# Expert and output-projection weights: all loads in the opening instead of one piece per head

## What was changed

All 13 expert pieces and the four output-projection pieces are issued in a row once the first two beta rows have been issued, ahead of the slot loop. `load(n)` keeps only the head's weights and beta. The lists of steps are also written in another form: the first and the last slots, which `run` used to derive from the slot lists by leaving out heads that don't exist, are written out, and the routing steps of the opening stand in them by name; the sequence of compute steps on each engine stays as it was.

```diff
@@ SyncE
             late_loads.append((k.down_w[0:REST, FM - 1, :], down_t[(FM - 1) * P:FALL, :]))
             assert len(late_loads) == EXPERT_LOADS
             wo_by_head = wo.rearrange("(h p) n -> p h n", p=P)
+            for dst, piece in late_loads:
+                sp.dma_start(dst, piece).then_inc(k.weights_loaded, 16)
+            for h in range(0, H, H // WO_LOADS):
+                sp.dma_start(k.wo_s[:, h:h + H // WO_LOADS, :], wo_by_head[:, h:h + H // WO_LOADS, :]
+                             ).then_inc(k.wo_loaded, 16)
 
             def load(n):
                 if n >= 2:
                     load_weights(n)
                     load_beta(n)
-                if 2 <= n < 2 + EXPERT_LOADS:
-                    sp.dma_start(*late_loads[n - 2]).then_inc(k.weights_loaded, 16)
-                if n == H - 1:
-                    for h in range(0, H, H // WO_LOADS):
-                        sp.dma_start(k.wo_s[:, h:h + H // WO_LOADS, :], wo_by_head[:, h:h + H // WO_LOADS, :]
-                                     ).then_inc(k.wo_loaded, 16)
...
-            run(SP_ORDER, (*OPENING, *HEADS), dict(load=load, spread_q=spread_queries, spread_u=spread_inverse))
+            steps = dict(load=load, spread_q=spread_queries, spread_u=spread_inverse)
+            walk(SP_OPENING, steps)
+            run(SP_ORDER, SLOTS, steps)
+            walk(SP_ENDING, steps)
@@ the lists of steps (SyncE's; those of the other engines are written out in the same way)
+SP_OPENING = """
+    load:0 load:1 load:2 spread_u:0 load:3 spread_q:0 spread_u:1 load:4"""
 SP_ORDER = """
     spread_q@0 spread_u@1 load@4"""
+SP_ENDING = """
+    spread_q:12 spread_u:13 spread_q:13 spread_u:14 spread_q:14 spread_u:15 spread_q:15"""
@@
 def run(order, slots, steps):
...
         for step, ahead in order:
-            n = slot + int(ahead)
             name, *which = step.split(".")
-            if n in (range(H, H + TURNS_LEFT) if name.startswith("chunk") else range(H)):
-                steps[name](n, *map(int, which))
+            steps[name](slot + int(ahead), *map(int, which))
+
+
+def walk(order, steps):
+
+    for entry in order.split():
+        step, n = entry.split(":")
+        name, *which = step.split(".")
+        steps[name](int(n), *map(int, which))
```

More of the change, by code:

```diff
@@ L48 @@
 TREE = [sum(KQT * P >> i for i in range(l)) for l in range(LEVELS + 1)]
-PE_ORDER = """
[L53 to L58, removed]
+PE_OPENING = """
+    k_proj.0:0 k_proj.1:0 f_proj:0 logits:0 route_turn:0 q_proj:0 q_sum:0 k_sum:0 v_proj.0:0 v_proj.1:0
+    gate_proj:0 k_proj.0:1 k_proj.1:1 turn_v:0 query_pairs:0 f_proj:1 pairs.0:0 q_proj:1 pairs.1:0 x.1:0
+    pairs.2:0 update.1:0 q_sum:1 x.2:0 pairs.3:0 update.2:0 k_sum:1 pairs.4:0 x.3:0 v_proj.0:1 update.3:0
+    v_proj.1:1 x.4:0 pairs.5:0 update.4:0 x.5:0 pairs.6:0 update.5:0 gate_proj:1 x.6:0 k_proj.0:2 update.6:0
+    turn_kb:0 k_proj.1:2 turn_v:1 err.0:0 query_pairs:1 f_proj:2 state.0:0 pairs.0:1 q_proj:2 rest.1:0 pairs.1:1
+    err.1:0 x.1:1 state.1:0 pairs.2:1 update.1:1 q_sum:2 rest.2:0 x.2:1 pairs.3:1 err.2:0 update.2:1 k_sum:2
+    state.2:0 pairs.4:1 x.3:1 v_proj.0:2 update.3:1 v_proj.1:2 rest.3:0 x.4:1 pairs.5:1 err.3:0 update.4:1
+    out.2:0 out.3:0 x.5:1 pairs.6:1 update.5:1 gate_proj:2 out_sum:0 x.6:1 k_proj.0:3 update.6:1 turn_kb:1
+    k_proj.1:3 turn_v:2 err.0:1 query_pairs:2 f_proj:3"""
@@ new lines @@
+PE_ORDER = """
+    state.0@0 pairs.0@1 q_proj@2 rest.1@0 pairs.1@1 err.1@0 x.1@1 state.1@0 pairs.2@1 update.1@1 q_sum@2
+    rest.2@0 x.2@1 pairs.3@1 err.2@0 update.2@1 k_sum@2 state.2@0 pairs.4@1 x.3@1 v_proj.0@2 update.3@1
+    v_proj.1@2 rest.3@0 x.4@1 pairs.5@1 err.3@0 update.4@1 out.2@0 out.3@0 x.5@1 pairs.6@1 update.5@1
+    gate_proj@2 out_sum@0 x.6@1 k_proj.0@3 update.6@1 turn_kb@1 k_proj.1@3 turn_v@2 err.0@1 query_pairs@2
+    f_proj@3"""
+PE_ENDING = """
+    state.0:12 pairs.0:13 q_proj:14 rest.1:12 pairs.1:13 err.1:12 x.1:13 state.1:12 pairs.2:13 update.1:13
+    q_sum:14 rest.2:12 x.2:13 pairs.3:13 err.2:12 update.2:13 k_sum:14 state.2:12 pairs.4:13 x.3:13 v_proj.0:14
+    update.3:13 v_proj.1:14 rest.3:12 x.4:13 pairs.5:13 err.3:12 update.4:13 out.2:12 out.3:12 x.5:13 pairs.6:13
+    update.5:13 gate_proj:14 out_sum:12 x.6:13 k_proj.0:15 update.6:13 turn_kb:13 k_proj.1:15 turn_v:14 err.0:13
+    query_pairs:14 f_proj:15 state.0:13 pairs.0:14 q_proj:15 rest.1:13 pairs.1:14 err.1:13 x.1:14 state.1:13
+    pairs.2:14 update.1:14 q_sum:15 rest.2:13 x.2:14 pairs.3:14 err.2:13 update.2:14 k_sum:15 state.2:13
+    pairs.4:14 x.3:14 v_proj.0:15 update.3:14 v_proj.1:15 rest.3:13 x.4:14 pairs.5:14 err.3:13 update.4:14
+    out.2:13 out.3:13 x.5:14 pairs.6:14 update.5:14 gate_proj:15 out_sum:13 x.6:14 update.6:14 turn_kb:14
+    turn_v:15 err.0:14 query_pairs:15 state.0:14 pairs.0:15 rest.1:14 pairs.1:15 err.1:14 x.1:15 state.1:14
+    pairs.2:15 update.1:15 rest.2:14 x.2:15 pairs.3:15 err.2:14 update.2:15 state.2:14 pairs.4:15 x.3:15
+    update.3:15 rest.3:14 x.4:15 pairs.5:15 err.3:14 update.4:15 out.2:14 out.3:14 x.5:15 pairs.6:15 update.5:15
+    chunk_gate.1:16 out_sum:14 x.6:15 chunk_gate.2:16 update.6:15 turn_kb:15 err.0:15 chunk_gate.0:16 state.0:15
+    rest.1:15 err.1:15 state.1:15 chunk_up.0:16 rest.2:15 err.2:15 chunk_up.1:16 state.2:15 chunk_up.2:16
+    rest.3:15 chunk_weight.0:16 chunk_weight.1:16 err.3:15 out.2:15 chunk_weight.2:16 out.3:15 chunk_gate.1:17
+    out_sum:15 chunk_gate.2:17 chunk_gate.0:17 chunk_up.0:17 chunk_up.1:17 chunk_up.2:17 chunk_weight.0:17
+    chunk_weight.1:17 chunk_weight.2:17 chunk_gate.1:18 chunk_gate.2:18 chunk_gate.0:18 chunk_up.0:18
+    chunk_up.1:18 chunk_up.2:18 chunk_weight.0:18 chunk_weight.1:18 chunk_weight.2:18"""
@@ new lines @@
+ACT_OPENING = """
+    route_exp:0 route_copy:0 k_square:0 f_abs:0 q_square:0 f_exp:0 f_relu:0 f_square:0 q_norm:0 f_large:0
+    f_log:0 tap.0:0 k_norm:0 decay:0 tap.1:0 tap.2:0 silu_set:0 silu_k:0 silu_q:0 k_square:1 silu_v:0 ln_set:0
+    f_abs:1 q_square:1 keep.1:0 f_exp:1 x.1:0 f_relu:1 keep.2:0 f_square:1 q_norm:1 x.2:0 keep.3:0 f_large:1
+    f_log:1 tap.0:1 keep.4:0 x.3:0 k_norm:1 decay:1 x.4:0 keep.5:0 query_next:0 tap.1:1 x.5:0 tap.2:1 keep_top:0
+    keep_next:0 x.6:0 query_top:0 silu_set:1 silu_k:1 solved:0 kb_tok:0 silu_q:1 err.0:0 k_square:2 silu_v:1
+    ln_set:1 f_abs:2 q_square:2 keep.1:1 err.1:0 f_exp:2 x.1:1 f_relu:2 keep.2:1 f_square:2 q_norm:2 x.2:1
+    keep.3:1 f_large:2 err.2:0 f_log:2 tap.0:2 keep.4:1 x.3:1 k_norm:2 decay:2 x.4:1 keep.5:1 err.3:0
+    query_next:1 tap.1:2 out_square:0 x.5:1 tap.2:2 keep_top:1 keep_next:1 out_norm:0"""
@@ L59 @@
 ACT_ORDER = """
     x.6@0 query_top@0 silu_set@1 silu_k@1 solved@0 kb_tok@0 silu_q@1 err.0@0 k_square@2 silu_v@1 ln_set@1
-    f_abs@2 q_square@2 keep.1@1 err.1@0 f_exp@2 x.1@1 f_relu@2 keep.2@1 f_square@2 q_norm@2 x.2@1
-    keep.3@1 f_large@2 err.2@0 f_log@2 tap.0@2 keep.4@1 x.3@1 k_norm@2 decay@2 chunk_silu@1 x.4@1
-    keep.5@1 err.3@0 query_next@1 tap.1@2 out_square@0 x.5@1 tap.2@2 keep_top@1 keep_next@1 out_norm@0"""
-DVE_ORDER = """
[L65 to L72, removed]
@@ new lines @@
+    f_abs@2 q_square@2 keep.1@1 err.1@0 f_exp@2 x.1@1 f_relu@2 keep.2@1 f_square@2 q_norm@2 x.2@1 keep.3@1
+    f_large@2 err.2@0 f_log@2 tap.0@2 keep.4@1 x.3@1 k_norm@2 decay@2 x.4@1 keep.5@1 err.3@0 query_next@1
+    tap.1@2 out_square@0 x.5@1 tap.2@2 keep_top@1 keep_next@1 out_norm@0"""
+ACT_ENDING = """
+    x.6:12 query_top:12 silu_set:13 silu_k:13 solved:12 kb_tok:12 silu_q:13 err.0:12 k_square:14 silu_v:13
+    ln_set:13 f_abs:14 q_square:14 keep.1:13 err.1:12 f_exp:14 x.1:13 f_relu:14 keep.2:13 f_square:14 q_norm:14
+    x.2:13 keep.3:13 f_large:14 err.2:12 f_log:14 tap.0:14 keep.4:13 x.3:13 k_norm:14 decay:14 x.4:13 keep.5:13
+    err.3:12 query_next:13 tap.1:14 out_square:12 x.5:13 tap.2:14 keep_top:13 keep_next:13 out_norm:12 x.6:13
+    query_top:13 silu_set:14 silu_k:14 solved:13 kb_tok:13 silu_q:14 err.0:13 k_square:15 silu_v:14 ln_set:14
+    f_abs:15 q_square:15 keep.1:14 err.1:13 f_exp:15 x.1:14 f_relu:15 keep.2:14 f_square:15 q_norm:15 x.2:14
+    keep.3:14 f_large:15 err.2:13 f_log:15 tap.0:15 keep.4:14 x.3:14 k_norm:15 decay:15 x.4:14 keep.5:14
+    err.3:13 query_next:14 tap.1:15 out_square:13 x.5:14 tap.2:15 keep_top:14 keep_next:14 out_norm:13 x.6:14
+    query_top:14 silu_set:15 silu_k:15 solved:14 kb_tok:14 silu_q:15 err.0:14 silu_v:15 ln_set:15 keep.1:15
+    err.1:14 x.1:15 keep.2:15 x.2:15 keep.3:15 err.2:14 keep.4:15 x.3:15 x.4:15 keep.5:15 err.3:14 query_next:15
+    out_square:14 x.5:15 keep_top:15 keep_next:15 out_norm:14 x.6:15 query_top:15 solved:15 kb_tok:15 err.0:15
+    err.1:15 err.2:15 chunk_silu:16 err.3:15 out_square:15 out_norm:15 chunk_silu:17 chunk_silu:18"""
@@ new lines @@
+DVE_OPENING = """
+    route_shift:0 route_probs:0 route_rank:0 route_rank:1 route_rank:2 route_rank:3 route_rank:4 route_rank:5
+    route_rank:6 route_rank:7 route_pick:0 series:0 q_norm:0 f_pick:0 conv.0.1:0 conv.0.2:0 conv.0.3:0 k_norm:0
```

(99 more changed lines are left out.)

## The program it belongs to

```python
xn = layernorm(x)                                  # x: 4 x 512 x 256
# attention, 16 heads of 128
q, k, v = silu(conv4(l2norm(xn @ Wq))), silu(conv4(l2norm(xn @ Wk))), silu(conv4(xn @ Wv))
beta = sigmoid(xn @ Wb)
g = -exp(A_log) * softplus(xn @ Wfa @ Wfb + dt_bias)
for t in range(S):                                 # per batch and head
    state = state * exp(g[t])
    err = v[t] - k[t] @ state
    state = state + beta[t] * outer(k[t], err)
    out[t] = scale * q[t] @ state
s = (rmsnorm(out) * rms_scale * sigmoid(xn @ Wga @ Wgb)) @ Wo
# experts: 8 routed (top 2) of width 176, one shared of width 352
y = sum_e w[e] * ((silu(xn @ Wg[e]) * (xn @ Wu[e])) @ Wd[e]) + (silu(xn @ Wsg) * (xn @ Wsu)) @ Wsd
result = x + s * silu(y)
```

## The kernel as it stood

| | before |
|---|---|
| median of 3 runs | 542.94 us (540.17 to 543.18) |
| span of the profiled execution, slowest core | 533.6 us (cores: 516.7 to 533.6) |
| TensorE matmul busy | 476.2 us (89%) |
| VectorE busy | 356.2 us (67%) |
| ScalarE busy | 346.7 us (65%) |
| DMA read from memory | 21.49 MB |
| instruction DMA queue | 76 packets, 1.25 MB |
| granted TensorE clock, mean of a core | 0.894 to 0.938 |
| output-projection pieces, issue to landing | 6.9 us median |

### One profiled run, no edit

The page is one execution under the profiler, slowest core; times in us unless marked ns, Lnnn a source line. Parts: engine busy times, 40 slices in busy tenths (PEclk is TensorE's granted clock), DMA queues, the critical chain, the costliest instruction groups (busy, mean ns, idle before and its releaser), DMA issues. The chain is left out here.

```text
span 533.6 us, 22871 instructions; the slowest of 8 cores (516.7 to 533.6 us)
## 1 busy us (share of the span) xinstructions
PE 476.2 (89%) x9388; PEld 333.0 (62%) x9388; DVE 356.2 (67%) x995; ACT 346.7 (65%) x834; POOL 69.2 (13%) x138
## 2 busy tenths in 40 slices
PE   3566899989999998989998999999979988999897
PEld 2223566656666666666666666666656666676686
DVE  2645568868888886865886889787768886233200
ACT  2185567949797877774977797777767883345100
POOL 2020202020303030302030303020203020000000
PEclk9879569979999998986998899798999998789999
DMA  5213030303031211110312031111150000000000
GB/s 115 65 25 92 4 95 8 101 4 100 6 101 27 77 45 60 44 59 6 103 32 79 9 101 45 36 44 33 45 182 8 4 8 4 10 1 5 20 10 11
DMA packets 25706, 24.34 MB, mean 46 GB/s; under 512 B 14979, under 2 KB 20451, under 8 KB 25603
## 3 DMA queue, kind: packets, MB, share of 16 engines
q1 hardware_dynamic: 25603, 22.87, 15.6%
HBM read 21.49 MB, written 0.29 MB: 41 GB/s over the span
## 5 line engine op out<-in xcount | busy, mean ns | idle before, releaser
L1187 DVE TENSOR_TENSOR KB<-KB,tree 128x256 f32<-128x256 f32 (+1 forms) x112 | 48.9, 437 | 18.1 <-PE pair_p L595 10.9
L445 POOL TENSOR_TENSOR f_fix<-f_series,f_pos 128x512 f32<-128x512 f32 x16 | 20.3, 1269 | 305.9 <-DVE f_series L1125 305.9
L1198 DVE TENSOR_TENSOR KQ<-KQ,tree 128x384 f32<-128x384 f32 x96 | 52.0, 542 | 0.0
L455 POOL TENSOR_TENSOR tree<-tree 128x384 f32<-128x384 f32 (+2 forms) x96 | 43.0, 448 | 50.9 <-ACT tree L885 44.7
L966 ACT ACTIVATE X<-solve_p 128x64 f32<-128x64 f32 (+1 forms) x96 | 24.4, 255 | 30.9 <-PE solve_p L648 28.3
L546 PE MATMUL fv_p<-xnT,weights 128*128 128x512 f32 x64 | 41.6, 739 | 1.4 <-DVE f_series L1125 1.4
L648 PE MATMUL solve_p<-T,pairT 32*32 32x16 f32 x2048 | 32.3, 187 | 8.8 <-issue 8.3
L936 ACT ACTIVATE pairT<-pair_p 128x64 f32<-128x64 f32 x64 | 14.6, 228 | 37.3 <-PE pair_p L595 36.6
L1111 DVE SCALAR_TENSOR_TENSOR acc_k<-proj,par,acc_k 128x511 f32<-128x511 f32 (+2 forms) x48 | 35.9, 749 | 3.7 <-ACT acc_k L836 1.0
L595 PE MATMUL pair_p<-KQ,KB 128*32 128x16 f32 (+1 forms) x2048 | 33.4, 200 | 4.5 <-issue 3.8
L648 PEld LDWEIGHTS solve_p<-T,pairT 32*32 32x32 f32 x2048 | 25.1, 114 | 18.9 <-issue 13.2
(11 more groups left out here) (199 smaller groups left out, 1129.5 us busy)
## 6 DMA issues: line engine op xcount, KB each, us to landing
weights<-in_wh SPq DMA_DIRECT2D x16, 512.0 KB, 3.6
betaT<-beta_scratch SPq DMA_DIRECT2D x16, 256.0 KB, 4.0
wo_s<-in_wo SPq DMA_DIRECT2D x4, 512.0 KB, 6.9
gate_w<-in_gate_t SPq DMA_DIRECT2D x4, 440.0 KB, 4.7
up_w<-in_up_t SPq DMA_DIRECT2D x4, 440.0 KB, 5.4
down_w<-in_down_t SPq DMA_DIRECT2D x3, 512.0 KB, 5.1
AqT<-Aq_blocks SPq DMA_DIRECT2D x64, 8.0 KB, 3.2
V_tok<-in_x SPq DMA_DIRECT2D x1, 512.0 KB, 4.2
```

The lines of the kernel that those rows point to most:

```text
L455: pool.tensor_tensor(decays(n, l + 1).unsqueeze(2), of[:, :, 0:1], of[:, :, 1:2], ALU.mult).then_inc(s.tree_step, 1)
L1187: dve.tensor_tensor(early, early, of[:, 0:last // (2 * L), 1:2].broadcast_to([P, last // (2 * L), L]), ALU.mult).then_inc(s.decay_step, 1)
L1198: dve.tensor_tensor(late, late, of[:, :, 0:1].broadcast_to([P, (KQT * P - first) // (2 * L), L]), ALU.mult).then_inc(s.decay_step, 1)
```

## Forecast, written ahead of the run

The prediction took TensorE, about 97% busy in a steady stretch, to bound the kernel wherever the change acts. It summed -3.4 - 5.5 + 3 = -6 us against 542.9 and predicted 538.0 us, range 532 to 545.

## Measured

Change in run time: -4.5%.

| | before | changed |
|---|---|---|
| median | 543.06 us (540.17 to 544.12, 4 runs) | 517.52 us (515.38 to 519.30, 4 runs) |
| ratio | | 0.9553, 95% interval 0.9499 to 0.9606 |
| span of the profiled execution, slowest core | 533.6 us | 516.0 us |
| the same, mean of 8 cores | 526.8 us | 511.6 us |
| TensorE matmul busy, slowest core | 476.2 us | 459.9 us |

The kernel is 25.5 us faster, about five times the 4.9 us that were forecast. Some timed runs of the experiments had a disturbed die, with a longer time at a lower clock; the medians include them, the intervals and the spans don't. Each compute engine has the same instructions in the same order as before; only SyncE's loads stand elsewhere. So the 16.3 us less of matmul time (the slowest cores are 4 and 5; over all 8 cores the mean falls from 471.0 to 458.5 us) is the same work at another clock.

The account below looks back on a forecast made before the run.

Parts of the forecast that it names:

- the price of a gap: TensorE's "issue" gaps, counted at their length: 3.42 us removed at the output-projection load, 11 x 0.5 = 5.5 us behind heads' loads.
- the output-projection burst: 2 MB load at 387.9 us: moving it removes the 3.42 us TensorE gap right behind it.
- each of eleven heads: Behind some eleven heads' loads, removing a 440 to 512 KB piece shortens the gap by a guessed 0.5 us, 5.5 us together.
- the gaps marked "issue": TensorE's waits on two lines, 19.0 us in 18 gaps, read as instruction fetches queued behind bulk data.
- the cost in the opening: Instruction fetches in the opening queue behind the added 7.5 MB burst: 3 us more for the gap at 47.5 to 51.7 us.
- the queue drained: Opening: 7.5 MB added from about 24 us takes 20.7 us at 363 GB/s, so the queue drains at about 45 to 50 us.
- the gap at 47.5 us: Opening gap at 47.5 to 51.7 us: stays or moves earlier, with 3 us more added for it.
- no data was late: Head 2's weights, issued at 38.4 us, land near 50 us, before first use at 71.1 us.
- The way to slower: VectorE or ScalarE fetches stall the head-0 chain, 24 to 46 us, for 10 us or more; per-head gaps stay; about 549 us.

## Review

### Why the prediction was wrong

**The main cause of the measured outcome.** The 25.5 us come mostly from TensorE's clock, which has two levels, 2.4 and 1.2 GHz; time at the lower one is called half clock here. Before, an expert piece followed each head's beta row directly. TensorE's instructions come in blocks of 16 KB through a DMA queue of their own, and behind such a burst a block came too late: the fetch of one and the same block, compared on all 8 cores, started when TensorE had started 10,554 matmuls and weight loads instead of 10,415, and TensorE stood for 1.70 us on average instead of 0.16 until it had arrived. Behind one such gap, of 1.96 us, the granted clock was 0.51 for 7 us. In the steady stretch of about 400 us between two fixed VectorE instructions, the time at half clock fell from 57.2 to 28.2 us with the change, worth 14.5 us, and the idle time from 25.4 to 18.4 us, worth 7.0; the stretch shrank by 18.6 us. With only the expert pieces put back behind beta the kernel took 534.65 us and was at half clock for 56.3 us again. With only the output-projection pieces put back to head 15 it took 521.30 us. And in a kernel with the change and six pauses of TensorE, 1.3 us each, with no bulk load added, the time at half clock rose from 28.2 to 46.5 us: idle time brings it without bulk traffic.

**The step that failed** was the price of a gap. The prediction counted a gap at its length: 3.42 us for the output-projection burst and 0.5 us for each of eleven heads, 8.9 us together. The gaps were sized fairly: idle time fell by 7.0 us, of which the pieces are 4.4 to 5.1 and the burst 1.9 to 2.6, depending on which of the two is moved first. The clock was not in the sum at all, although the profile before had it: a mean of 0.894 to 0.938 per core is 6 to 11% below full speed, which in a span of 530 us is 33 to 56 us, far more than the 19.0 us of gaps on core 4. The page's clock line has slices at 5 and 6 tenths, and a window right behind a gap shows 0.51. The clock gave 14.5 us in that stretch of the profiled executions, and 19 us by the mean clocks of five executions before and four with the change.

The missing term can be checked against the Trainium skill: "TensorE: Matmul & The Clock Gate", Part 1 on the HAM clock gate, says that TensorE falls to half rate after idle time and comes back after sustained work. The trace agrees in kind, with 0.51 behind a 1.36 us pause that no bulk traffic surrounded. But such short idle time brought it only in part of the cases (28 of 48 pauses), and the text there names longer idle time; the measurement decides.

**Right:** the prediction read the gaps marked "issue" as instruction fetches queued behind bursts of loads. All 69 such gaps of over 1 us in the kernel before (8 cores, from 45 us after the start to 75 us before the end) end 1.2 to 1.6 us after an instruction block has arrived. With the same pieces moved to the middle of the slot, 8.1 us behind beta, the block compared above came as early as with the change (at 10,412), TensorE did not stand for it, and the kernel took 515.01 us, as good as the change itself.

**Right in size, in part by luck:** the cost in the opening, put at 3 us. At 77 us the cores were 3.0 us later on average, with 3.7 us more idle time of TensorE from its first instruction on. Its course was another. The prediction had the queue drained at 45 to 50 us and the gap at 47.5 us staying or moving earlier, with head 2's weights issued at 38.4 us. The timelines of the changed kernel, core 4, show the issues and TensorE:

```profile
40.92 6.98 SPq L493 DMA_DIRECT2D wo_s<-in_wo  x4
48.09 1.07 SPq L441 DMA_DIRECT2D weights<-in_wh  x1
...
50.97 0.43 PE L777 MATMUL solve_p<-X,U 32*32 32x16 f32 x28 [2.57 <-issue]
...
59.93 2.08 PE L645 MATMUL ssq_p<-rnorm_k,ones 128*128 128x512 f32 x2 [5.98 <-issue]
```

and the DMA view of its window from 25 to 57 us:

```profile
DMA packets 5655, 8.80 MB, mean 275 GB/s; under 512 B 328, under 2 KB 4136, under 8 KB 5653
```

The load ran at 275 GB/s and not at 363, SyncE was itself held at its issues (6.98 us for four), head 2's weights were issued at 48.1 instead of 38.4 us, and the traffic ended near 58.5 us. The gap at 47.5 us shrank to 2.57 us and a second one of 5.98 us appeared where the burst drained. Head 2's weights are first used near 73.7 us, so no data was late, as forecast.

**The way to slower** that the prediction named, VectorE or ScalarE stalled for 10 us or more in the opening with the gaps in the heads staying, did not occur: the opening took 3.0 us longer, and the gaps in the heads did shrink.

### What to carry to other kernels

A gap of TensorE is to be priced with the clock behind it: put windows of 5 to 7 us around it and read the granted clock, and compare the mean clock of the core with 1 before anything else is summed. In this kernel, which streams many small TensorE instructions, a bulk load delayed their fetch: an expert piece directly behind beta cost what the same piece 8 us later did not. Loads with a free buffer may go anywhere, so keep them off the back of other loads, and don't judge them by whether their data is in time alone. To see whether a fetch is what TensorE waits for, compare the end of a gap marked "issue" with the packets of the instruction queue.

### What the runs showed of the hardware that was not expected

- Pauses of 1.3 us on average, six in a kernel, with 7.8 GB/s around them in the median, were enough to bring TensorE to 1.2 GHz: 18.3 us more at half clock for 4.8 us more of idle time.
- Every one of the 54 half-clock stretches of before and the 25 of the changed kernel (all 8 cores, 80 us after the start to 75 us before the end) has idle time of TensorE shortly ahead of it, 0.66 us or more; of the other moments at full clock about one in six has. The reverse doesn't hold: on core 4 of the changed kernel a gap of 1.5 us at 231 us was followed by none. Total idle time doesn't decide it either: the kernel with pieces in mid-slot idles 20.3 us with 29.4 us at half clock, and that with the pauses 23.2 us with 46.5. The length of the gap doesn't either: the 28 pauses with a half-clock stretch and the 19 at full clock without one have the same mean, 1.3 us. Which gap brings the half clock stays open.
- The Trainium skill, "DMA: Bandwidth & Descriptors", section "Queues, rings and completion order", says that a DMA engine goes round the queue rows packet by packet. By that a fetch in a row of its own should need little time beside a bulk load. The traces don't bear this out: on all 8 cores of the kernels before, changed, with the expert pieces back and with them in mid-slot, the 42nd q8 packet starts only as the burst ahead of it runs out, with at most about 0.2 MB of it still to land. That speaks for a fetch that is served late, but no record has the time at which a fetch was asked for, so this stays open.
- 17 loads in a row held up the issuing engine, SyncE: four DMA issues took 6.98 us in the opening, against 2.21 us for the same four at head 15 before.
